# Attention operands fetched with overlapping and repeated rows: four transfers a batch in place of twelve, two for the maxima in place of four

## What was changed

A batch's pieces go to DRAM in three transfers (keys 0 to 2, queries 0 to 2, queries 0 and 1 once more) behind a blank slot. One transfer per half of the heads then reads the 12 key rows three times, and one reads the query rows as four blocks of 12 rows, each starting one slot (4 rows) after the block before. All nine pairs of pieces are in the sum, and 48 of the 64 rows are written instead of 26. The maxima are transposed in another order and take two transfers, each onto two partitions. The operands read come to 672 KB a batch instead of 400, the pieces written to 256 KB instead of 192. Three transfers plus four plus two make nine; before it was one plus twelve plus four.

```diff
--- before.py
+++ after.py
@@ -113,7 +113,7 @@
 def macaron(nc, x, gate_wT, gate_b, w0T, b0T, w1T, b1T, w2T, b2, wqT, wkT, wvT, woT, bo, out):
     x_dram = x.rearrange("b (p j) d -> p b j d", j=2)
     out_dram = out.rearrange("b (p j) d -> p b j d", j=2)
-    kq_dram = nc.dram_tensor("kq_pieces", [NB, 4, 2, HALF, S], BF16)
+    kq_dram = nc.dram_tensor("kq_pieces", [NB, 3 * PIECES, HALF, S], BF16)
     x_rows = [nc.dram_tensor(f"x_rows{i}", [ROWS, XCOLS], F32) for i in range(2)]
     y_rows = [nc.dram_tensor(f"y_rows{i}", [region_blocks(i) * SLOTS, P], F32) for i in range(REGION_OF[SECOND])]
     y_tokens = nc.dram_tensor("y_tokens", [2 * TOKENS + DUMP, P], F32)
@@ -912,7 +912,11 @@
 
     NJ = 4
     HG = NH // NJ
-    KP, KM = 24, 26
+
+
+    KP, KM = 0, 2
+    BLOCK = PIECES * DH
+    BLANK, Q0 = PIECES, PIECES + 1
     SCALE = float(P // NH) ** -0.5
     UR = NH
 
@@ -1028,7 +1032,7 @@
         n = NH * b + h
         if kc == 0:
             if h == 0:
-                wait(pe, m_in, 64 * (b + 1))
+                wait(pe, m_in, 32 * (b + 1))
             if not first(n, 2):
                 wait(pe, exp_done, n - 1)
         r, at = divmod(h, HH)
@@ -1042,7 +1046,7 @@
         n = UR * b + k
         if j == 0:
             if k == 0:
-                wait(pe, ops_in, 16 * 12 * (b + 1))
+                wait(pe, ops_in, 16 * 4 * (b + 1))
                 if first(b, 4):
                     wait(pe, ones_in, 32 * (b + 1))
             if not first(n, len(SA)):
@@ -1184,13 +1188,13 @@
     def act_mT(act, b):
         wait(act, mT_ready, b + 1)
         if not first(b):
-            wait(act, m_in, 64 * b)
+            wait(act, m_in, 32 * b)
         nc.scalar.activation(mT[:], ps[0:2 * NH, MISC_B, 0:P].bitcast(BF16), ACT.Copy).then_inc(mT_copied, 1)
 
     def act_project(act, b):
         wait(act, proj_ready, b + 1)
         if not first(b):
-            wait(act, pieces_out, 16 * b)
+            wait(act, pieces_out, 48 * b)
         nc.scalar.activation(kqp[:, 0, :], ps[:, misc_bank("project", b), 0:S], ACT.Copy).then_inc(p0_done, 1)
         if not first(b, VR):
             wait(act, pv_done, HG * (b - VR + 1))
@@ -1356,9 +1360,11 @@
         wait(dve, max_done, UR * (b + 1))
         if not first(b):
             wait(dve, mT_ready, b)
-        nc.vector.tensor_copy(mp[:, :, 0, :], nm[:]).then_inc(m_step, 1)
+        high, low = (mp[:, :, 0:2, i * HH:(i + 1) * HH] for i in range(2))
+        least = nm[:].rearrange("p c (r h) -> p c r h", r=2)
+        nc.vector.tensor_copy(high, least).then_inc(m_step, 1)
         wait(dve, m_step, b + 1)
-        nc.vector.tensor_tensor(mp[:, :, 1, :], nm[:], mp[:, :, 0, :], ALU.subtract).then_inc(m_ready, 1)
+        nc.vector.tensor_tensor(low, least, high, ALU.subtract).then_inc(m_ready, 1)
 
     def dve_otok(dve, b, pair):
         n = 2 * b + pair
@@ -1431,7 +1437,9 @@
         if b == 0:
             sp_constant_rows(sp, 0)
         wait(sp, pieces_ready, b + 1)
-        sp.dma_start(kq_dram[b, 0:3].rearrange("a i c t -> (i c) a t"), kqp[:]).then_inc(pieces_out, 16)
+        for at, i, n in ((0, 0, PIECES), (Q0, 1, PIECES), (Q0 + PIECES, 1, PIECES - 1)):
+            sp.dma_start(kq_dram[b, at:at + n].rearrange("a c t -> c a t"),
+                         kqp[i * HALF:(i + 1) * HALF, 0:n, :]).then_inc(pieces_out, 16)
 
     def sp_operands(sp, b, sl):
         wait(sp, rows_ready, UR * (b - 1) + 1)
@@ -1440,28 +1448,20 @@
                 sp_constant_rows(sp, b)
         else:
             wait(sp, cols_ready, NH * (b - 3))
-        wait(sp, pieces_out, 16 * (b + 1))
+        wait(sp, pieces_out, 48 * (b + 1))
         for r in range(2):
-            heads = slice(r * HH * S, (r + 1) * HH * S)
-            kq = kq_dram[b].rearrange("a i (d h) t -> a i d (h t)", d=DH)[:, :, :, heads]
             kv, qv = (half(t[sl], r).rearrange("p h t -> p (h t)") for t in (ka, qa))
-            at = 0
-            for n in (3, 2, 1):
-                sp.dma_start(kv[at:at + n * DH, :], kq[0:n, 0]).then_inc(ops_in, 16)
-                at += n * DH
-            at = 0
-            for piece, n in enumerate((3, 2)):
-                sp.dma_start(qv[at:at + n * DH, :], kq[piece, 1].unsqueeze(0).broadcast_to([n, DH, HH * S])).then_inc(ops_in, 16)
-                at += n * DH
-            rows = kq_dram[b].rearrange("a i (d h) t -> (a i d) (h t)", d=DH)[5 * DH:5 * DH + KM - at, heads]
-            sp.dma_start(qv[at:KM, :], rows).then_inc(ops_in, 16)
+            k, q = (kq_dram[b, at, r * HH:(r + 1) * HH] for at in (0, BLANK))
+            row, slot = NH * S, HALF * S
+            keys = bass.AP(tensor=k.tensor, offset=k.offset, ap=[[0, PIECES], [row, BLOCK], [1, HH * S]])
+            queries = bass.AP(tensor=q.tensor, offset=q.offset, ap=[[slot, PIECES + 1], [row, BLOCK], [1, HH * S]])
+            sp.dma_start(kv[BLOCK:(PIECES + 1) * BLOCK, :], keys).then_inc(ops_in, 16)
+            sp.dma_start(qv[0:(PIECES + 1) * BLOCK, :], queries).then_inc(ops_in, 16)
 
     def sp_max(sp, b, sl):
         wait(sp, mT_copied, b + 1)
-        for i in range(KM - KP):
-            for r in range(2):
-                at = NH * i + HH * r
-                sp.dma_start(half(qa[sl], r)[KP + i:KP + i + 1], mT[at:at + HH, :]).then_inc(m_in, 16)
+        for r in range(2):
+            sp.dma_start(half(qa[sl], r)[KP:KM], mT[r * NH:(r + 1) * NH, :]).then_inc(m_in, 16)
 
     def sp_step(sp, s, sl):
         if valid(s + 1):
@@ -1692,8 +1692,8 @@
             if g == 0:
                 act.wait_ge(zeros_made, 2)
             for b in range(g * NB // EARLY, (g + 1) * NB // EARLY):
-                act.dma_start(kq_dram[b, 3, 0, 0:3 * NH].rearrange("(n i) t -> n i t", i=2),
-                              no_rows[0:3 * NH // 2, :, 0:P].bitcast(BF16)).then_inc(kq_zeroed, 16)
+                act.dma_start(kq_dram[b, PIECES].rearrange("(n i) t -> n i t", i=2),
+                              no_rows[0:HALF // 2, :, 0:P].bitcast(BF16)).then_inc(kq_zeroed, 16)
         for part in range(min(LISTS)):
             route["act_cols"](act, part)
         for q in all_steps:
```

## The program it belongs to

```python
left = x[..., :E // 2]
q = (left @ Wq.T).reshape(N, S, H, Dh)      # 16 heads of 4 channels
k = (left @ Wk.T).reshape(N, S, H, Dh)
v = (left @ Wv.T).reshape(N, S, H, Dh)
energy = jnp.einsum('nqhd,nkhd->nqkh', q, k)
att = jax.nn.softmax(energy / scale, axis=2)
out = jnp.einsum('nqkh,nkhd->nqhd', att, v)
return out.reshape(N, S, E // 2) @ Wo.T + bo
```

## Where the time went without the edit

| what | before |
|---|---|
| time, median of 3 runs | 662.13 us (661.42 to 663.11) |
| the profiled execution, its own time | 662.92 us |
| its span in the trace | 661.1 us |
| attention's first and last score matmul start at | 203.0 us, 495.2 us |
| busy in the stretch 280 to 320 us: TensorE, VectorE, ScalarE, GpSimd | 36.08, 36.08, 31.81, 25.72 of 40 us |
| DMA engines' share in that stretch | 0.20, at 60 GB/s |
| granted TensorE clock, 220 to 240 us; 280 to 320 us | 0.51; 1.00 |

### Profiler output for the unedited kernel

How to read it: one execution, slowest core, us unless ns; L and a number is a source line. 1 busy time by engine, 2 the same in 40 slices (tenths; PEclk the granted TensorE clock), 3 DMA queues, 4 the chain that set the end, 5 groups by cost and what they waited for, 6 DMA issues and landing times.

```text
span 661.1 us, 14606 instructions
## 1 busy us (share of the span) xinstructions
PE 550.3 (83%) x4465; PEld 374.5 (57%) x4465; DVE 417.8 (63%) x1578; ACT 367.4 (56%) x867; POOL 373.7 (57%) x458
## 2 busy tenths in 40 slices
PE   3449999999997687989898979989986999999940
PEld 3338888899894233334343434343434888989940
DVE  6937657334337777789797978969723744444426
ACT  2125445455552267687777767867782555655620
POOL 3777756841323655566878774624243677765650
PEclk9999999999998579799898989989996999999985
DMA  8776647675442211112222221111021475555529
GB/s 278 238 225 208 202 141 233 194 240 180 150 135 71 62 56 56 56 55 59 67 72 67 69 68 56 52 55 42 19 82 54 141 225 190 177 166 178 161 63 358
DMA packets 66155, 86.02 MB, mean 130 GB/s; under 512 B 11424, under 2 KB 46976, under 8 KB 66080
## 3 DMA queue, kind: packets, MB, share of 16 engines
q1 hardware_dynamic: 53312, 63.29, 30.2%
q0 software_dynamic: 8640, 17.97, 8.9%
q10 hardware_dynamic: 4128, 3.83, 1.7%
HBM read 31.85 MB, written 30.56 MB: 94 GB/s over the span
## 4 chain that ended last, share of the span: by engine, by line
PE 44%; DVE 11%; POOL 11%; issue 11%; SPq 11%; DMA 6%; ACT 5%; POOLq 0%; ACTq 0%; DVEq 0%
PE ps L722 19%; PE ps L736 9%; DVE attn_nm L1351 4%; PE ps L1066 3%; PE ps L1035 3%; POOL x_rows L468 3%; PE ps L711 2%; SPq L1450 2%; DMA experts_x<-x_rows 2%; POOL attn_yg L1259 2%; SPq L851 2%; SPq L1454 2%; POOL route_rstd L300 1%; ACT attn_pt L1169 1%; DMA attn_qa<-attn_mT 1%
## 5 line engine op out<-in xcount | busy, mean ns | idle before, releaser
L1351 DVE TENSOR_REDUCE attn_nm<-ps 128x2 f32<-128x512 f32 x256 | 167.3, 682 | 38.3 <-PE ps L1051 37.5
L1169 ACT ACTIVATE attn_pt<-ps 128x512 f32<-128x512 f32 x256 | 146.2, 594 | 54.4 <-PE ps L1035 52.5
L722 PE MATMUL ps<-experts_xT,experts_w 128*128 128x256 f32 x680 | 168.6, 392 | 0.0
L793 DVE SCALAR_TENSOR_TENSOR experts_act<-ps,route_cols,experts_silu 128x256 f32<-128x256 f32 x170 | 81.1, 483 | 135.1 <-ACT experts_silu L757 126.2
L468 POOL DMA_INDIRECT x_rows<-route_xn,route_rows x128 | 126.5, 988 | 69.4 <-issue 35.6
L722 PEld LDWEIGHTS ps<-experts_xT,experts_w 128*128 128x128 f32 x680 | 124.9, 194 | 14.7
L1035 PE MATMUL ps<-attn_qa,attn_ka 64*128 64x256 bf16 x512 | 100.5, 287 | 26.8 <-ACT attn_pt L1169 17.1
L757 ACT ACTIVATE experts_silu<-ps,route_cols 128x256 f32<-128x256 f32 x170 | 80.2, 473 | 74.3 <-PE ps L722 71.8
L1051 PE MATMUL ps<-attn_ka,attn_qa 64*128 64x256 bf16 x512 | 102.0, 297 | 9.5 <-DVE attn_nm L1351 6.7
L736 PE MATMUL ps<-w_table,experts_act 128*128 x680 | 99.7, 283 | 1.0 <-ACT experts_y_tokens L769 0.7
L829 POOL DMA_INDIRECT y_tokens<-experts_y_tokens,experts_to x78 | 74.7, 958 | 38.6 <-ACT experts_y_tokens L774 22.2
(11 more groups left out here) (173 smaller groups left out, 679.2 us busy)
## 6 DMA issues: line engine op xcount, KB each, us to landing
experts_w<-w_table SPq DMA_DIRECT2D x85, 256.0 KB, 2.8
experts_x<-x_rows SPq DMA_DIRECT2D x85, 132.0 KB, 2.2
y_rows<-experts_y_tokens SPq DMA_DIRECT2D x46, 128.0 KB, 2.2
x_rows<-no_rows SPq DMA_DIRECT2D x24, 132.0 KB
kq_pieces<-attn_kqp SPq DMA_DIRECT2D x16, 192.0 KB
x_rows<-route_xn,route_rows POOLq DMA_INDIRECT x128
second_y<-y_tokens SPq DMA_DIRECT2D x8, 256.0 KB, 7.0
second_y<-y_tokens ACTq DMA_DIRECT2D x8, 256.0 KB, 7.8
```

The costliest lines, as they stand in the source:

```text
L722: mm = pe.matmul(ps[:, q % 2 * 2 + k, w * SLOTS:(w + 1) * SLOTS], m["w"][:, q % WR, at + k * P:at + (k + 1) * P], m["xT"][:, q % 2], start ...
L793: nc.vector.scalar_tensor_tensor(out=m["act"][:, q % 2, k], in0=ps[:, q % 2 * 2 + k, SLOTS:2 * SLOTS], scalar=route["col"](part, at, CH + ...
L1169: nc.scalar.activation(pt[:, g % 2, j, :], ps[:, SBK[h % 2], :], ACT.Exp, scale=SCALE).then_inc(exp_done, 1)
L1351: nc.vector.tensor_reduce(nm[:, qc, 2 * pair:2 * pair + 2], ps[:, SA[(UR * b + k) % len(SA)], :].rearrange("p (j t) -> p j t", t=S), AX.X, ...
```

## On the chip

Run time went up by 3.9%.

| what | before | after |
|---|---|---|
| time, median | 662.13 us (5 runs, 657.98 to 664.99) | 687.21 us (5 runs, 686.03 to 699.15) |
| ratio to before, 95% interval | | 1.0386 (1.0346 to 1.0425) |
| the profiled execution, its own time | 662.92 us | 699.15 us |
| its span in the trace | 661.1 us | 697.4 us |
| score matmuls of the columns, first and last start | 231.6 us, 495.2 us | 236.0 us, 532.5 us |

The profiled execution of after was its slowest, 12 us above the median, so that its trace shows more than the 25 us of the medians. It is read here for the mechanism; its sizes are checked against the experiments.

A forecast was written before the change was run, and what follows sets the result against it. The prediction took the SyncE queue's transfers to hold some attention steps, with at most 13.1 us of waits to win. Gains of 4 to 5, twice 1, 2 to 3 and perhaps 1 us were summed as 9 to 10: 652.5 us, range 645 to 659.

The forecast's parts named there:

- the price of the operand reads in front of the maxima: SyncE queue between attention steps: 672 KB of operands instead of 400 give back about 1 us, DMA engines a fifth busy.
- The shorter issue path: SyncE queue between attention steps: eight operand issues (5.0 us) and two for the maxima (1.3 us) come off the path.
- The two added issues of the pieces: SyncE queue, after GpSimd's last piece: two more issues for the pieces add about 1.2 us to the path.
- The four terms: From last piece to next columns: pieces land 2.1 us, twelve operand issues 7.5, four maxima issues 2.7, last landing 1.8.
- What could be won: Waits ending with these transfers bound the gain: 10.5 us for maxima, 2.6 for first operands, 13.1 us; 9 to 10 forecast.
- The step near 232 us: Attention step beginning near 232 us: wins 4 to 5 us, since its pieces come from a GpSimd chain that does not move.
- The two steps after it: Attention steps near 248 and 264 us: then held by TensorE's own work, they win 1 us each.
- The steps without slack: Operand transfers land so late that 12 such steps each wait 1 us more: 674 us; slower by over 0.3% had chance 0.06.

## Afterwards

### Why the prediction was wrong

**The wrong step was the price of the operand reads in front of the maxima.** The prediction said that 672 KB instead of 400 should give back about 1 us in front of the maxima, because the DMA engines were only a fifth busy. In the step near 220 us the maxima landed 8.53 us after the start of their last issue instead of 1.77, so 6.8 us were given back. Of these about 2 us come from the larger load and 4 to 5 from the shorter issues, which leave the reads less time, by the estimate given below with the issue path. A fifth busy was read as four fifths free. In the changed kernel the engines are again only 0.19 to 0.21 busy while TensorE stands and waits for them: a share averaged over 16 engines does not tell a light load on all from a full load on three.

**The main cause.** In the changed kernel the repeats and the shifts of the rows are the outermost dimension of the reads, 3 blocks and 4 blocks. The transfers then run on three and four DMA engines, 192 KB a batch on the busiest, and the 16 KB of maxima that the next step needs stand behind them in the same queue. With the blocks replaced by outermost dimensions of 36 and 48, and the same 672 KB in as many transfers, the kernel took 650.95 us instead of 687.21, and the wait of the column matmuls for the maxima fell from 28.5 us to 1.4 (each in its profiled execution). That kernel reads other rows; with the twelve rows outermost and the repeats inside, which computes the same nine pairs, it took 654.08 us. Halving the load of the busiest engines in two independent ways, by twice as many blocks or by rows half as long, gave 658.19 and 654.47 us. The packets in flight count the engines: hardly ever more than 4 in the changed kernel, 8 with twice as many blocks, 12 with the rows outermost, 16 with 36 and 48. This agrees with the Trainium skill, DMA: Bandwidth & Descriptors, section Why a DMA increments its semaphore by 16 and not by 1, by which a transfer runs on the largest number of engines up to 16 that divides the slowest dimension of both of its sides.

**The shorter issue path: right in size, worth nothing here.** Eight operand issues and two of the maxima fewer were to take 6.3 us off. In the step near 220 us the stretch from the first operand issue to the start of the last of the maxima went from 9.6 to 3.6 us. But from the first operand issue to the landing of the maxima it went from 11.4 to 12.1 us. The kernel before already put 144 KB a batch on its two busiest engines (counted from its outermost dimensions of 3, 2 and 1), and its share while they drained was 0.20 too; its twelve slow issues left the time for it. So the path had a second bound close behind the issues, and the prediction did not look for it. With 96 KB on the busiest engines this stretch took 7.4 to 7.8 us and with 192 KB 12.1, so 144 KB would take about 10 us by an estimate: without any larger load the shorter issues would have won 1 to 2 us of the 6. No run tested that.

**The two added issues of the pieces: undersized.** They were priced at 1.2 us. From the first issue to the landing the pieces took 2.1 us before and 4.2 us after, so 2.1 us more. In sum the path was to be 5 us shorter, or 4 with the larger operands; it became 2.9 us longer (16.4 us, from 13.5). (The four terms that the prediction gave for the 13.5 us add up to 14.1, as the last issue is in two of them.)

**What could be won: the sum holds once the transfers are spread, its parts do not.** The waits that ended with these transfers bounded the gain at 13.1 us, and 9 to 10 us were forecast (the terms given add up to 9 to 11). The reads with 36 and 48 outermost are 13.0 us under the kernel before (650.95 against 663.96 us), the version that computes the nine pairs 9.9 us. The gain was there, and the form of two reads turned it into a loss. That the sum comes out so close is partly luck. The step near 232 us was to win 4 to 5 us. With 36 and 48 outermost its column matmuls started at 229.99 us instead of 231.64, only 1.65 us earlier: the path was 10.4 us instead of 13.5, and its pieces, which were not to move, left 1.5 us later (219.56 us, from 218.09). The two steps after it were to win 1 us each; one step further the pieces left at 275.46 us instead of 283.99, a gain of 8.5 us.

**The steps without slack: named, but given too little chance.** The prediction saw that the steps in which the maxima landed just before TensorE was done had nothing to spare, and priced 1 us more in twelve of them at 674 us. That is what happened, larger and by the same few engines: over 13 steps of the SyncE queue's timeline the pieces of one batch followed those of the last by 19.2 us ((469.04 - 219.62)/13) instead of 17.0 ((438.99 - 218.09)/13). This was in the profiled execution of 699.15 us; the median is 25 us over before. Part of it is TensorE's granted clock, which in the stretch of 280 to 320 us was 0.84, a mean of full speed (2.4 GHz) and the lower level (1.2 GHz), and 1.00 before (a column matmul took 304 ns on average, 287 before); TensorE had stood idle for up to 5.3 us ahead of its steps. With 36 and 48 outermost it was 0.96 there. How much the clock alone costs was not separated.

The other part of the change, the maxima onto two partitions in two transfers, was kept in all four kernels. In the one with the rows outermost the maxima landed 2.71 us after the start of their last issue, 1.77 us before, so its form costs about 1 us there beside what it saves in issues. It was not run alone.

### What to carry to other kernels

Before merging transfers with a clever access pattern, look at the outermost dimension on both sides: repeats and shifts belong inside, rows or partitions outside. Work out the bytes on the busiest DMA engine, not the sum, and ask which small urgent transfer is issued right behind the large ones. A low mean DMA share while an engine waits for a transfer can mean too few engines, and not spare bandwidth: here it was 0.20 in both kernels. Before taking issues off a path, ask how long the reads behind them need on their busiest engine, since the slow issues may have hidden it.

### What the runs showed of the hardware that was not expected

- Reads with three and four blocks outermost hold the mean DMA share at 0.19 to 0.21 and 72 to 74 GB/s; the same bytes as 36 and 48 rows reach 283 GB/s in one microsecond, at a share of 1.13. A share over 1 shows that these shares are counted from packets that overlap, so they are rough.
- The issue of an operand read took 0.30 to 0.43 us where its pattern has two dimensions and 0.62 to 0.89 us where it has three, in the changed kernel and the four made from it; with half rows it was 0.62 to 0.83 us. The number of dimensions alone does not set it: the kernel before issued its pieces, with three dimensions on the DRAM side, in 0.39 to 0.52 us.
- Three transfers of the pieces with 64 rows each landed 2.8 to 4.2 us after the start of the last issue; the one with 128 rows landed after 2.1.
